# Score maxima brought to the stacked queries by one transfer into four rows, and a new order of work

## The diff under test

The maxima are now held in the order (high or low, odd, pair of heads, j, g), so the transpose gives 128 rows of 128 queries in just the order of the four destination rows. The product has 128 columns instead of 512, VectorE copies it without a mask, and one transfer of 64 KB writes rows 96, 104, 112 and 120 of qstack, 16 KB each. The rows between are zeroed once by GpSimd, and kstack's selector rows are 1 in those four alone. Besides, the orders of all engines and of the DMA queue are laid out anew, with the bank ring that goes with them.

```diff
-MROWS = 2 * 2 * G * 2
+MROW_STEP = 8
-        maxima = sb("maxima", [P, 2, KV // 2, 2, 2 * G])
-        mrow = sb("mrow", [P, KV // 2, 2, 2, 2 * G], F32R)
-        mrep = sb("mrep", [P, G, P], F32R)
+        maxima = sb("maxima", [P, 2, 2, KV // 2, 2, G])
+        mrow = sb("mrow", [P, 2, 2, KV // 2, 2, G], F32R)
+        mrep = sb("mrep", [P, P], F32R)
...
             def stack_q(q):
+                if isinstance(q, int) and q == 0:
+                    sp.wait_ge(qstack_zeros, 1)
...
             def stack_maxima(q):
                 wait(sp, "mrep_done", q, 0)
-                for p in range(KV // 2):
-                    sp.dma_start(qstack[96:96 + MROWS, p].bitcast(F32),
-                                 mrep[MROWS * p:MROWS * (p + 1)].bitcast(F32).unsqueeze(1).broadcast_to([MROWS, 2, G, P])
-                                 ).then_inc(maxrow_in[p], 16)
+                sp.dma_start(qstack[96:P:MROW_STEP].rearrange("r p j g l -> r (p j g) l").bitcast(F32),
+                             mrep[:].bitcast(F32)).then_inc(maxrow_in, 16)
...
+            def setup_query_rows():
+                nc.gpsimd.memset(qstack[:].bitcast(F32), 0.0).then_inc(qstack_zeros, 1)
...
             def max_spread(q, plan, i):
-                mm(banks[:, slot(plan, "m")], mrow[:].rearrange("x p j t m -> x (p j t m)"),
-                   ident_r[:].unsqueeze(1).broadcast_to([P, G, P]), start=True, stop=True).then_inc(sem["m_ps"], 1)
+                mm(banks[:, slot(plan, "m"), 0:P], mrow[:].rearrange("x t o p j g -> x (t o p j g)"),
+                   ident_r[:], start=True, stop=True).then_inc(sem["m_ps"], 1)
...
             def scores(q, plan, i, j, kv, masked):
-                    pe.wait_ge(maxrow_in[p], (q + 1) * 16)
+                    pe.wait_ge(maxrow_in, (q + 1) * 16)
...
             def max_rows(q, plan):
-                tt(mrep[:], banks[:, slot(plan, "m")].rearrange("p (g l) -> p g l", g=G),
-                   gmask.unsqueeze(2).broadcast_to([P, G, P]), ALU.mult).then_inc(sem["mrep_done"], 1)
+                cp(mrep[:], banks[:, slot(plan, "m"), 0:P]).then_inc(sem["mrep_done"], 1)
```

The order of VectorE in an iteration, around the maxima:

```diff
                     score_max(q, plan, 0, 3)
                     score_max(q, plan, 1, 0)
+                    score_max(q, plan, 1, 1)
                     q_low(q, plan, 2)
-                    score_max(q, plan, 1, 1)
                     score_max(q, plan, 1, 2)
+                    q_low(q, plan, 3)
                     score_max(q, plan, 1, 3)
-                    q_low(q, plan, 3)
...
                     max_split(q)
+                if s1:
+                    ctx_low(i, plan, 0)
+                if s2:
                     max_rows(q, plan)
+                if s1:
+                    energy_max(i, plan, 1, 0)
+                    energy_max(i, plan, 1, 1)
+                    energy_max(i, plan, 1, 2)
+                    ctx_low(i, plan, 1)
                 if s0:
                     z_low(i, plan, 0)
```

More of the change, by code:

```diff
@@ L62 @@
 C_ONES = C_KVMASK + KV
-C_GMASK = C_ONES
-C_ODD = C_GMASK + G
+C_ODD = C_ONES
 C_MODD = C_ODD + 2
-C_LN = C_MODD + 4
+C_LN = C_MODD + 2
 LN_CONSTANTS = (1.0 / N, LN_EPS, 0.25, -0.5, 1.5)
@@ L246, in build_xattn @@
         qstack_in = [es.enter_context(nc.semaphore(f"qstack_in{p}")) for p in range(KV // 2)]
-        maxrow_in = [es.enter_context(nc.semaphore(f"maxrow_in{p}")) for p in range(KV // 2)]
+        maxrow_in = es.enter_context(nc.semaphore("maxrow_in"))
+        qstack_zeros = es.enter_context(nc.semaphore("qstack_zeros"))
         dens_in = es.enter_context(nc.semaphore("dens_in"))
@@ L443, in iteration @@
                     gather_values(q, 0)
+                    gather_denominators(q, 1)
                 if s1:
                     next_mask(i)
+                if s3:
+                    store(i - 2, 0)
                 if s2:
-                    gather_denominators(q, 1)
+                    gather_values(q, 1)
                 if s3:
                     store(i - 2, 1)
-                if s2:
-                    gather_values(q, 1)
                 if s1:
                     stack_k(i)
-                if s3:
-                    store(i - 2, 0)
             def first_iteration(i, load_next, s1, s2, s3, setup=False):
+                if load_next:
+                    next_x(i)
                 if s1:
                     next_mask(i)
+                if setup:
+                    load_late_weights()
                 if load_next:
-                    next_x(i)
                     next_y(i)
                 if setup:
-                    load_late_weights()
                     gather_flags()
@@ L478, in last_iteration @@
                 if s2:
-                    gather_denominators(q, 1)
+                    gather_denominators(q, 0)
                 if s3:
@@ L482, in last_iteration @@
                 if s2:
+                    gather_values(q, 0)
+                    gather_denominators(q, 1)
                     gather_values(q, 1)
@@ L631, in iteration @@
                     newton_root(i - 2)
+                    scale_shift(i - 2, 0)
+                if s1:
+                    add_bias(i, 0, 0)
+                if s2:
+                    residual_bias(q, 0)
                 if split_next:
                     split_x(i + 1, 0)
-                if s3:
-                    scale_shift(i - 2, 0)
+                    split_x(i + 1, 1)
+                if s1:
+                    add_bias(i, 0, 1)
+                    add_bias(i, 1, 0)
                 if s3 and (s1 or s2):
                     scale_shift(i - 2, 1)
-                if s2:
-                    residual_bias(q, 0)
-                    residual_bias(q, 1)
                 if s1:
-                    add_bias(i, 0, 0)
-                    add_bias(i, 0, 1)
                     scale_values(i, 0)
[L645 to L648, removed]
+                    add_bias(i, 1, 1)
+                    scale_values(i, 1)
                 if split_next:
@@ L663, in first_iteration @@
             def first_iteration(i, s1, s2, s3, split_next, setup=False):
+                if setup:
+                    setup_query_rows()
                 if s1:
@@ L669, in first_iteration @@
                     add_bias(i, 0, 1)
+                if split_next:
+                    split_x(i + 1, 1)
+                if s1:
                     add_bias(i, 1, 0)
                 if split_next:
-                    split_x(i + 1, 1)
+                    split_y(i + 1, 0)
                 if s1:
@@ L686, in first_iteration @@
                 if s1:
+                    spread_k(i)
                     x2_low(i, 0)
@@ L699, in last_iteration @@
                 if s2:
+                    residual_bias(q, 0)
+                    residual_bias(q, 1)
                     at_low(q, 0)
-                    residual_bias(q, 0)
                     at_low(q, 1)
-                    residual_bias(q, 1)
             pool.wait_ge(cst_in, 16)
@@ L912, in iteration @@
                 if s1:
+                    tva_project(i, plan, 0, 0)
                     energy(i, plan, 0, 3)
-                    tva_project(i, plan, 0, 0)
                 if s2:
@@ L927, in iteration @@
                 if s1:
+                    tva_project(i, plan, 0, 3)
                     tva_project(i, plan, 1, 0)
[L929 to L932, removed]
                 if s2:
@@ L935, in iteration @@
                 if s1:
+                    tva_project(i, plan, 1, 1)
                     tva_project(i, plan, 1, 2)
-                if s2:
-                    residual_transpose(q, plan, i, 1)
-                if s1:
+                    ctx_transpose(i, plan, 0)
                     tva_project(i, plan, 1, 3)
[L941 to L944, removed]
                     ctx_transpose(i, plan, 1)
                 if s2:
+                    residual_transpose(q, plan, i, 0)
+                    residual_transpose(q, plan, i, 1)
                     max_spread(q, plan, i)
@@ L950, in iteration @@
                     energy(i, plan, 1, 1)
+                    energy(i, plan, 1, 2)
                 if s2:
@@ L960, in iteration @@
                     scores(q, plan, i, 1, 0, masked)
+                if s0:
+                    z_project(i, plan, 0)
+                if s2:
+                    values(q, plan, i, 0, 0)
+                    scores(q, plan, i, 1, 1, masked)
+                if s1:
+                    energy(i, plan, 1, 3)
+                if s2:
+                    values(q, plan, i, 0, 1)
                 if s1:
                     kv_project(i, plan, "v", 1, "v_ps")
[L963 to L969, removed]
                 if s2:
@@ L973, in iteration @@
                     scores(q, plan, i, 1, 4, masked)
+                if s0:
+                    z_project(i, plan, 1)
+                if s2:
                     scores(q, plan, i, 1, 5, masked)
@@ L996, in first_iteration @@
                 if s1:
-                    ctx_transpose(i, plan, 0)
```

(119 more changed lines are left out.)

60 lines of the change are left out of this document (10 added, 50 removed), and 30 rows, old and new, of tables (FIRST_WIDE_USES, LAST_WIDE_USES, WIDE_USES).

## The computation

```python
x_q, x_k = w_qk @ y, w_qk @ x;  x_v = w_v @ x + b_v
attention = softmax(x_q.T @ x_k); attention /= 1e-7 + attention.sum(axis=1, keepdims=True)
x = x + relu(w_t @ (x - x_v @ attention) + b_t)
q = x @ Wq + bq;  k, v = y @ Wk + bk, y @ Wv + bv            # 32 query heads, 8 key heads
attn = softmax(q @ k.T * 0.25 + mask)                        # per head
z = attn @ v @ Wo + bo + x
out = (z - mean(z)) * rsqrt(var(z) + 1e-6) * gamma + beta
```

## Baseline

| | before |
|---|---|
| time, median of 3 runs | 886.73 us (885.75 to 888.23) |
| time of the profiled execution | 885.36 us |
| its span | 883.5 us |
| mean granted TensorE clock | 0.943 |
| TensorE matmul busy | 786.0 us, 89% |
| VectorE busy | 597.9 us, 68% |
| ScalarE busy | 488.3 us, 55% |
| GpSimd busy | 561.7 us, 64% |
| chain that ended last | PE 62%, SPq 13%, DVE 8%, DMA 6%, issue 5% |
| L872 (scores) idle before it | 39.4 us, of it 38.9 us on the DMA qstack<-mrep |

### One profiled run, no edit

The page is one execution under the profiler, slowest core; times in us unless marked ns, Lnnn a source line. Parts: engine busy times, 40 slices in busy tenths (PEclk is TensorE's granted clock), DMA queues, the critical chain, the costliest instruction groups (busy, mean ns, idle before and its releaser), DMA issues.

```text
span 883.5 us, 17327 instructions
## 1 busy us (share of the span) xinstructions
PE 786.0 (89%) x5015; PEld 619.9 (70%) x5015; DVE 597.9 (68%) x1016; ACT 488.3 (55%) x1067; POOL 561.7 (64%) x769
## 2 busy tenths in 40 slices
PE   6699989899898989989898999989899998988662
PEld 5576868678586867868686786868778686866431
DVE  4785948768485785858577685858768585866633
ACT  5547474655737465573746557374655747465050
POOL 3937494865858577585857658494866749473144
PEclk9989999999999999999999999999999999999776
DMA  8233252514334251433525143352514325242420
GB/s 315 65 102 96 73 132 90 144 56 112 101 101 119 86 144 66 110 104 101 125 86 150 58 115 96 100 131 89 142 62 118 99 89 131 89 96 72 101 84 24
DMA packets 58764, 92.23 MB, mean 104 GB/s; under 512 B 10480, under 2 KB 28528, under 8 KB 58608
## 3 DMA queue, kind: packets, MB, share of 16 engines
q1 hardware_dynamic: 58016, 91.60, 36.8%
q10 hardware_dynamic: 720, 0.28, 0.2%
HBM read 24.72 MB, written 8.39 MB: 37 GB/s over the span
## 4 chain that ended last, share of the span: by engine, by line
PE 62%; SPq 13%; DVE 8%; DMA 6%; issue 5%; POOL 5%; ACT 1%; DVEq 0%; POOLq 0%; ACTq 0%
PE banks L781 13%; SPq L373 12%; PE banks L872 11%; PE banks L885 7%; DMA qstack<-mrep 4%; PE banks L897 4%; DVE maxima L1527 4%; PE banks L899 4%; PE banks L898 4%; PE banks L819 3%; POOL atl L618 3%; PE banks L821 3%; PE banks L820 3%; PE banks L843 2%; DVE ql L1520 2%
## 5 line engine op out<-in xcount | busy, mean ns | idle before, releaser
L1477 DVE TENSOR_REDUCE negmax<-banks 128x1 f32<-128x512 f32 x128 | 84.5, 682 | 139.1 <-PE banks L768 139.1
L1527 DVE TENSOR_REDUCE maxima<-banks 128x4 f32<-128x512 f32 x256 | 160.1, 683 | 12.6 <-PE banks L843 12.5
L1184 ACT ACTIVATE prob<-banks 128x512 f32<-128x512 f32 x256 | 133.8, 607 | 33.8 <-PE banks L872 32.5
L872 PE MATMUL banks<-qstack,kstack 128*128 128x512 f32 x256 | 101.4, 527 | 39.4 <-DMA qstack<-mrep 38.9
L781 PEld LDWEIGHTS banks<-ta,att 128*128 128x128 f32 x1024 | 119.0, 190 | 4.1 <-POOL ta L553 1.3
L781 PE MATMUL banks<-ta,att 128*128 128x130 f32 x1024 | 119.6, 275 | 0.9 <-POOL ta L553 0.9
L872 PEld LDWEIGHTS banks<-qstack,kstack 128*128 128x128 f32 x256 | 61.1, 247 | 84.3 <-issue 74.2
L1553 DVE RECIPROCAL dens<-dens 128x512 f32<-128x512 f32 x32 | 107.1, 3346 | 17.3 <-DMA dens<-sides 17.3
L1118 ACT ACTIVATE att<-banks,negmax 128x512 f32<-128x512 f32 x128 | 87.4, 685 | 47.4 <-DVE negmax L1477 47.4
L618 POOL TENSOR_TENSOR atl<-at,ath 128x512 fp32r<-128x512 f32 x32 | 47.0, 1468 | 99.5 <-ACT ath L1196 99.5
L1169 ACT ACTIVATE qh<-banks,bq_s 128x256 fp32r<-128x256 f32 x64 | 30.4, 476 | 92.2 <-PE banks L821 92.2
(11 more groups left out here) (144 smaller groups left out, 1950.4 us busy)
## 6 DMA issues: line engine op xcount, KB each, us to landing
qstack<-qh SPq DMA_DIRECT2D x128, 128.0 KB, 2.3
xs<-in_x SPq DMA_DIRECT2D x16, 512.0 KB, 3.7
ys<-in_ctx SPq DMA_DIRECT2D x16, 512.0 KB, 3.7
kstack<-kph SPq DMA_DIRECT2D x128, 64.0 KB, 2.0
qstack<-ql SPq DMA_DIRECT2D x64, 128.0 KB, 2.3
qstack<-mrep SPq DMA_DIRECT2D x64, 128.0 KB, 2.3
dens<-sides SPq DMA_DIRECT2D x64, 128.0 KB, 2.0
out_x<-late SPq DMA_DIRECT2D x32, 256.0 KB, 2.1
```

Of the source, the lines that this page charges most:

```text
L872: last = mm(o, kstack[:, j, 2 * p + odd], qstack[:, p, j], start=True, stop=not masked)
L1184: nc.scalar.activation(prob[:, 2 * p + odd], banks[:, slot(plan, f"st{j}{kv}")], exp_f).then_inc(sem["prob_done"], 1)
L1527: nc.vector.tensor_reduce(maxima[:, 0, p, :, 2 * g:2 * g + 2], banks[:, slot(plan, f"mx{g}{p}")].rearrange("x (j o s) -> x j o s", j=2, o= ...
```

## On the chip

The edit saved 3.7% of the run time.

| | before | after |
|---|---|---|
| time, median | 887.48 us (885.75 to 888.92, 4 runs) | 854.42 us (851.83 to 857.93, 4 runs) |
| ratio | | 0.9631, 95% interval 0.959 to 0.9671 |
| span of the profiled execution | 883.5 us | 853.4 us |
| mean granted TensorE clock | 0.943 | 0.965 |

The account below looks back on a forecast made before the run. It took the chain to the mrep transfer, with TensorE's hole ahead of the scores, as the bound: 0.6 us earlier plus 0.7 us faster scores, 1.3 us an iteration, 20 us over fifteen, giving 866.5 us, 852 to 882 8 times in 10.

Parts of the forecast that it names:

- The last ql, moved ahead of one maximum: VectorE, ahead of the fourth maximum of its group: twelve issues, mrep transfer and scores start 0.6 us earlier.
- The 64 KB transfer into four partitions lands as the old one did: DMA queue, ahead of the scores: one 64 KB transfer for four of 128 KB, landing taken as unchanged.
- The way to a loss: mrep transfer lands about 2.5 us later, hole grows nearly 2 us net, about 905 us; slower given 0.10.
- The narrower spread: Spread and copy ahead of the mrep transfer: stay hidden behind the issues; mrep had 0.46 us in hand.
- Faster scores give 0.7 us an iteration: Scores behind the hole: could give 2.1 us, counted as 0.7, as ScalarE needs 4.45 us for eight exponentials.
- a clock that stays up: Behind the hole, if short enough: perhaps 1 us more in each iteration, given as reason for the low end.
- The rest of the reordering counts for nothing: Other order changes: move z and one energy product across the hole, counted as nothing.

## Review

### Why the prediction was right, and too small

The forecast was faster, 866.5 us within 852 to 882; measured were 854.42 us. Direction and path were right, the gain was 33 us instead of 20, and one term of the sum was mis-sized.

**Main cause.** TensorE waits once in each iteration, just ahead of the scores, for the transfer that brings the maxima. In the kernel before this wait was 2.25 us, and behind it the granted clock fell to 0.56 over 3.9 us, a mix of the two levels, 1.2 and 2.4 GHz. In the changed kernel the wait is 1.52 us and the clock stays at 1.00. This clock is the largest part of the gain, 16 to 18 of the 33 us. It was shown in both directions. With only the last ql (the low part of the queries' fourth group, which releases the stack's twelve DMA issues) put back behind one more maximum, the changed kernel waits 2.12 us, its clock falls to 0.69, and it takes 880.86 us; with three useless matmuls added in the wait, which start nothing sooner, the clock is 1.00 again and it takes 862.52 us. The 18 us between the two (20 us by their ratios to the kernel before, 0.9941 and 0.9711, since they ran on different chips) are the clock's; the 8 us left to the changed kernel are the chain's, 0.62 us an iteration in the traces (49.51 against 48.89 us). In the same way the kernel before with the new transfer alone takes 880.33 us, and with four useless matmuls in its 2.40 us wait 864.24 us. The trace of the changed kernel with the late ql shows the price of one fall without any added work: in one iteration, behind a wait of 2.07 us, the clock stayed at 1.00 and the iteration took 49.45 us; in the next, behind 2.08 us, it fell, nine scores took 3.90 instead of 2.31 us, and the iteration took 51.19 us.

So a wait of about 2 us makes the fall likely, not certain. Of the fifteen full iterations in each trace, the clock fell in fifteen of the kernel before, in twelve of the changed kernel with the late ql, in three of the changed kernel (the first three) and in two of each kernel with the wait filled. What decides it between equal waits is not shown.

**Both halves were needed.** The new transfer alone gave 7 us, the new orders alone 1 us (ratio 0.9991, interval 0.9972 to 1.001), both together 33 us. With the transfer alone the wait stayed at 2.40 us. With the orders alone it was 1.37 us, but the four copies then fed the scores in pieces, with waits of 0.16 and 0.18 us between them, and the clock fell to 0.53 all the same. The Trainium skill, page "TensorE: Matmul & The Clock Gate", section "A second HAM failure mode: psum-queue depth-cycling", describes a related case, a clock that swings because TensorE idles briefly and often between groups of matmuls (there from cycling through PSUM banks). By that account the copies could bring the clock down though the first wait is short; the steady iterations of the orders alone agree, at 0.53, but one early iteration, with waits of 1.68, 0.19 and 0.14 us, kept it at 1.00. Besides, the copies cost time at full clock too: there nine scores and the product behind them started over 3.23 us, against 2.16 us in the changed kernel.

Point by point:

- *The last ql, moved ahead of one maximum, starts the stack's issues 0.6 us sooner.* Right: from the first qh (the queries' high part) to the first issue 8.98 us became 8.40. But it needs the narrow copy as well. In the kernel before with this swap alone the wide copy of mrep (the transposed maxima, which the transfer reads) became the last to be ready, an iteration fell only from 51.33 to 51.21 us, and the time was 883.83 us.
- *The 64 KB transfer into four partitions lands as the old one did.* Nearly: 2.55 to 2.60 us from launch to landing instead of 2.35 to 2.39. The way to a loss, a landing 2.5 us later, did not come about.
- *The narrower spread (the product that transposes the maxima) and copy stay hidden.* Right in the changed kernel: mrep was ready 0.73 us ahead of its launch.
- *Faster scores give 0.7 us an iteration, since ScalarE needs 4.45 us for the first eight exponentials.* This is the term that failed. The stretch from the first score to the next iteration's first qh gave 2.02 us. ScalarE's pace did not cap it, because TensorE had other products to do and did not wait for ScalarE: it was busy in 31.81 of the 32.11 us of that stretch before and in all 30.09 us after, with 194 matmuls in both, so that what the clock gave back came through in full. Nor were the 4.45 us ScalarE's own pace: with the new transfer alone it took 4.03 us for the same eight, though the scores were still slow (nine in 3.92 us), since they no longer waited for separate copies. The prediction named a clock that stays up as a possibility worth about 1 us more an iteration and kept it out of the sum; with it the sum would have been 2.3 us an iteration, and 2.41 us were measured.
- *The rest of the reordering counts for nothing.* Not quite. The first score of all comes 3.8 us later: ScalarE now takes the sum of the masks ahead of the first layer's work, and waits 3.6 us for their transfer. The start of the changed kernel's chain (start us, us, what):

```profile
3.50 13.16 DMA prob<-in_mask
16.69 2.00 ACT prob L1210 x2
```

With the new orders and the old copies the first score came at 73.36 us as well, and at 71.36 us with the new transfer in the old orders, so most of this delay can be the orders'. How much is open, as the start varies by itself: with the last ql moved alone in the kernel before, which changes nothing ahead of the loop, the first score came at 71.33 us instead of 69.62. What the other moves are worth inside an iteration was not isolated; the kernels with the wait filled leave little for them, 49.51 us an iteration in the new orders with the late ql against 49.77 and 49.61 us in the old orders.

### What to carry to other kernels

When the granted clock is low just behind a wait of TensorE, price that wait twice: its own length, and the slow products behind it. If it can't be removed, look for a reordering that shortens it or for work, even useless work, to put in it; here three or four surplus matmuls in each iteration were worth 16 to 18 us. And do not cap a gain by the length of another engine's busy group before asking whether the engine that gains waits for that group: TensorE was busy 31.81 of the 32.11 us behind the first score, so ScalarE's eight exponentials did not hold it back.

### What the runs showed of the hardware

The size of the clock's effect was not expected: 0.6 us more of waiting cost 26 us of 854, and 18 of them came back with useless work. In one steady iteration of each kernel, the waits behind which the clock stayed at 1.00 were 1.28, 1.43 and 1.52 us, those behind which it fell 1.81, 2.12, 2.25 and 2.40 us, and 1.37 us where small waits followed. This is no sharp line: in other iterations of these traces the clock also stayed at 1.00 behind single waits of 1.71, 1.99, 2.07, 2.31 and even 3.30 us. Nor is it known why the steady iterations of all five kernels whose clock fell took nearly the same time, 51.0 to 51.4 us, though their waits ranged from 1.3 to 2.6 us. The changed kernel itself shows both in its first iterations. TensorE's timeline at the first, second and fourth group of scores, and the windows from about there:

```profile
73.40 2.93 PE L875 MATMUL banks<-qstack,kstack 128*128 128x512 f32 x7 [1.88 <-DMA qstack<-mrep]
...
123.58 2.90 PE L875 MATMUL banks<-qstack,kstack 128*128 128x512 f32 x9 [1.99 <-DMA qstack<-mrep]
...
226.00 2.33 PE L875 MATMUL banks<-qstack,kstack 128*128 128x512 f32 x9 [1.52 <-DMA qstack<-mrep]
```

```profile
73.40:76.50 3.10, 3.10 (x8) 2.50 (x9) 0.00 (x0) 2.59 (x6) 3.02 (x4) 0.58 0.22 84
...
123.50:126.50 3.00, 2.92 (x10) 2.42 (x11) 0.00 (x0) 2.41 (x6) 2.92 (x4) 0.76 0.30 115
...
226.00:229.00 3.00, 3.00 (x16) 2.21 (x19) 0.00 (x0) 2.50 (x7) 2.92 (x4) 1.00 0.26 98
```

Behind 1.88 and 1.99 us the clock is 0.58 and 0.76 (and 0.63 behind the third wait, of 2.97 us), behind 1.52 us it is 1.00. The page "TensorE: Matmul & The Clock Gate" of the Trainium skill, section "HAM oscillation — how this bites in real kernels", tells of a kernel whose clock falls anew at every step because it waits for a DMA there. The trace agrees that this can happen at every step, with a fall in each iteration before, to 0.56 in the one shown, and none in the changed kernel from the fourth to the fifteenth of its sixteen groups of scores; but the waits on that page are about 3 to 5 us long, and here the clock fell behind waits of about 2.2 us.

One transfer of 64 KB that writes 16 KB into each of four partitions landed 2.55 to 2.60 us after its launch, where 128 KB into 32 partitions took 2.35 to 2.39 us: half the bytes landed 0.2 us later. Whether the few partitions are the reason was not isolated. The page "DMA: Bandwidth & Descriptors" of the Trainium skill, section "Rules for kernel authors", advises to gather many small transfers into one. Here four into one, with the narrower product and copy that go with it, gave 7 us of 887 by itself, and it was a condition for the 33.
